# State-space and expert kernel: C spread by a DMA per state, three norms applied by ScalarE

## The chip, the cores and the metric

The kernel runs on one core of a Trainium2 chip. The metric is the time of one execution in device microseconds (us). The engines are named as the profile names them: PE is TensorE (PEld its weight loads), DVE is VectorE, ACT is ScalarE, POOL is GpSimd and SP is SyncE.

## The reference, cut to what matters

The input is 8 batches of 1024 tokens of 128 channels. Per batch the reference computes a state-space layer (Mamba), a mixture of experts, an attention-like layer, and the same mixture of experts again; each takes a layer-normed input and adds its result to the residual.

```
x = x + mamba(layernorm(x))        # 256 inner channels, 16 states
x = x + experts(layernorm(x))      # 8 experts, top 2, gelu
x = x + attention(layernorm(x))
x = x + experts(layernorm(x))

# in mamba, per token t, inner channel d and state n:
#   h[d,n] = exp(delta*A[n]) * h[d,n] + delta*B[t,n]*xs[d]
#   y[d]   = sum over n of h[d,n] * C[t,n]
# layernorm(x) = (x - mean) / sqrt(var + eps), over the 128 channels
```

B[t,n] and C[t,n] are scalars per token and state, the same for all inner channels. With the inner channels on the 128 partitions and the tokens along the free dimension, each needs a row of 1024 values that is the same on all partitions.

## The kernel before, in words

The work is a pipeline over batches, written out by hand for each engine. A step `i` (11 of them) does the state-space layer of batch `i`, the first experts (f = 0) of batch `i-1`, the attention of batch `i-2` and the second experts (f = 1) of batch `i-3`; it also prepares batch `i+1`. A step has eight slots, B0 to B3 and A0 to A3, and each engine runs through them in order. Slot s holds the states n = 2s and 2s+1 and one group of experts: f = 1 in the B slots, f = 0 in the A slots. Batches 0 to 7 have states, so the first eight steps carry them; the last three hold experts, attention and norms only.

**A state on DVE.** `times_b` (L807) multiplies du by row n of B, in two halves of 512 tokens; `scan` (L817) runs the recurrence, two instructions of 128x1024; `times_c` (L828) multiplies the result in place by row n of C, again in two halves. Each multiplies 128x2x512 elements. POOL then issues a DMA that adds the 1 MB of `hs` onto `ypost` (`sum_states`, L406). `hs` has two buffers, so `times_b` of a state waits for the sum of the state two before.

**B and C on all partitions.** `prep_high` (L491, ACT) and `prep_split` (L785, DVE) keep the 32 rows of B and C as a high and a low part in `bcs`. `spread` (L1105, PE) multiplies a selecting column by `bcs` and so writes a row of B or C, 512 tokens, to all partitions of a bank of PSUM. There are three `bc_bank`; a state has four uses (B in two halves, C in two halves). PE works a slot in 8 units and issues one spread per unit, one use ahead: use u waits until DVE has consumed use u-3.

**Experts.** A group is two experts by two halves of the tokens. In units 0 to 3 PE issues two `expert_in` each (L1141), ACT applies gelu to each result (L569, into `hid`); in units 4 to 7 PE issues `expert_out` (L1153), ACT scales it by the gate (`weigh_expert`, L562), POOL issues a DMA that adds it onto `xres` (L433). All go through three `ffn_bank` of PSUM. ACT loads the gelu table at each slot with experts (L647) and the exp/ln set after the gelus (L591). Between them ACT makes `dA` for each state (`decay`, L527).

**Norms.** For each of LN_FFN1, LN_ATT and LN_FFN2 DVE computes the statistics (`norm_stats`), ACT a reciprocal root (`norm_rsqrt`), DVE a Newton step (L743 to L746) and eight instructions that write the normalized tokens `fn` (`norm`, L850). PE transposes them (`turn_normed`, L1125). LN_FFN1 is made in slot B1 and transposed from B2 unit 0; LN_ATT is made at the end of B3 and transposed from A0 unit 0; LN_FFN2 is made in A2 and transposed from A2 unit 4. In step 9 the attention slots are shifted by three.

**Order around the change.** ACT runs `prep_high` for the first half of batch i+1 as its last work of B3, and DVE's first work in A0 is `prep_split`, which waits for it. PE computes `head_logits` in A0 unit 7, and DVE takes them (L899) right after the second `times_c` of A0. `piX` holds the tokens of the next batch until their norm is made in B0, and the attention's weights from A1 on. SP issues only the loads of tokens (L335, L342) and the stores of results (L348). POOL's own arithmetic is `gate_y` (L413), `add_bias` (L421) and the softplus of the next batch (L390, L395, L397).

## Time and profile before

| | |
|---|---|
| median of 3 runs | 2058.95 us (2058.64 to 2062.77) |
| the profiled execution | 2062.03 us |
| its span | 2060.3 us |
| mean granted clock of PE | 0.889 |
| busy PE / DVE / ACT / POOL | 1689.5 / 1606.8 / 1297.3 / 511.6 us |
| first and last scan | 81.0 and 1761.9 us |
| DMA queue of POOL (accumulates) | 201.35 MB, 51.8% of the 16 engines' span |
| DMA queue of SP | 15.34 MB, 2.6% |

The profiled execution took 1.7 us more than its span, and 3.1 us more than the median. The states lie between 81 and 1766 us; the stretches of that part named below are one batch of states each. A busy time adds the lengths of instructions, and those of one engine overlap a little (two `times_c` halves of 1.22 us take 2.35 us together). "A <- B" in a row of waits means that A's engine sat idle until B's instruction released it.

### The profile page before, as it was taken

How to read it: one execution, taken by the hardware profiler on the slowest of the kernel's cores; microseconds unless marked ns; L12 is line 12 of the kernel's file. 1: busy time of each engine (PE TensorE's matmuls, PEld its weight loads, DVE VectorE, ACT ScalarE, POOL GpSimd, SP SyncE). 2: the span in 40 equal slices, each digit the busy share in tenths (PEclk: the TensorE clock that was granted, in tenths of full speed). 3: DMA queues.
4: the chain of work that ended last, by engine and by line, in shares of the span. 5: the costliest groups of instructions: out<-in, count | busy, mean ns of one | idle time of the engine just before them, and what ended most of it. 6: DMA issues, size and time to landing. Idle time of an engine off the chain costs nothing. (4 is left out here: it accounts for less than half of the span.)

```text
span 2060.3 us, 21024 instructions
## 1 busy us (share of the span) xinstructions
PE 1689.5 (82%) x7218; PEld 1003.8 (49%) x7218; DVE 1606.8 (78%) x2247; ACT 1297.3 (63%) x2317; POOL 511.6 (25%) x445
## 2 busy tenths in 40 slices
PE   5464368866888999789987999799978998999987
PEld 2121133543454655554554655454555555676665
DVE  2799999889898988897889988997888999323220
ACT  1544425753657767576857677575857676676766
POOL 0001310350125213331225113331225222222212
PEclk9575568976889999999989999899989999999999
DMA  3155445664555757466656666465646776443334
GB/s 84 36 117 102 92 94 106 123 132 97 103 97 100 141 113 138 92 120 120 123 98 115 131 121 130 92 123 112 123 88 127 143 153 123 82 77 57 62 67 78
DMA packets 83674, 218.03 MB, mean 106 GB/s; under 512 B 7229, under 2 KB 33904, under 8 KB 67184
## 3 DMA queue, kind: packets, MB, share of 16 engines
q0 software_dynamic: 55296, 201.35, 51.8%
q1 hardware_dynamic: 28272, 15.34, 2.6%
q8 instruction: 58, 0.95, 0.2%
q14 instruction: 48, 0.39, 0.1%
HBM read 11.14 MB, written 4.19 MB: 7 GB/s over the span
## 5 line engine op out<-in xcount | busy, mean ns | idle before, releaser
L817 DVE TENSOR_TENSOR_SCAN hs<-dA,hs 128x1024 f32<-128x1024 f32 x256 | 607.6, 2415 | 3.1
L1141 PE MATMUL ffn_bank<-fnT,w1s 128*128 128x512 f32 x1024 | 546.9, 660 | 49.4 <-ACT hid L569 34.2
L1153 PE MATMUL ffn_bank<-w2s,hid 128*128 128x128 f32 x4096 | 525.5, 285 | 0.0
L1153 PEld LDWEIGHTS ffn_bank<-w2s,hid 128*128 128x128 f32 x4096 | 489.0, 196 | 54.5 <-issue 54.5
L1105 PE MATMUL bc_bank<-bcs,sel 64*128 64x512 f32 x512 | 279.7, 554 | 235.3 <-DVE hs L828 201.5
L569 ACT ACTIVATE hid<-ffn_bank 128x512 f32<-128x512 f32 x512 | 296.0, 597 | 187.3 <-PE ffn_bank L1141 185.8
L433 POOL DMA_DIRECT2D xres<-wout_tmp x256 | 243.1, 994 | 681.1 <-ACT wout_tmp L562 634.0
L562 ACT ACTIVATE wout_tmp<-ffn_bank,wt 128x128 f32<-128x128 f32 x1024 | 290.8, 380 | 141.7 <-PE ffn_bank L1153 138.2
L807 DVE TENSOR_TENSOR hs<-du,bc_bank 128x1024 f32<-128x1024 f32 x256 | 303.2, 1216 | 78.6 <-PE bc_bank L1105 77.7
L1105 PEld LDWEIGHTS bc_bank<-bcs,sel 64*128 64x128 f32 x512 | 104.0, 206 | 486.4 <-DVE hs L828 224.3
L406 POOL DMA_DIRECT2D ypost<-hs x128 | 117.2, 916 | 820.2 <-DVE hs L828 812.6
L828 DVE TENSOR_TENSOR hs<-hs,bc_bank 128x1024 f32<-128x1024 f32 x256 | 301.5, 1217 | 19.7 <-PE bc_bank L1105 15.6
L1141 PEld LDWEIGHTS ffn_bank<-fnT,w1s 128*128 128x128 f32 x1024 | 184.9, 201 | 269.9 <-issue 166.9
L527 ACT ACTIVATE dA<-delta,Aneg 128x2048 f32<-128x2048 f32 x128 | 256.4, 2011 | 22.3 <-DVE hs L817 12.2
L1075 PE MATMUL prep_bank<-xnT,tapw 128*128 128x512 f32 x256 | 135.4, 678 | 3.2 <-ACT ypost L479 2.3
L591 ACT ACT_TABLE_LOAD x85 | 109.1, 1283 | 2.3 <-PEq L1278 0.8
L479 ACT ACTIVATE ypost<-prep_bank,cols 128x512 f32<-128x512 f32 x32 | 22.0, 687 | 128.6 <-PE prep_bank L1075 128.6
L1075 PEld LDWEIGHTS prep_bank<-xnT,tapw 128*128 128x128 f32 x256 | 53.8, 219 | 71.0 <-issue 65.0
L485 ACT ACTIVATE zs<-prep_bank 128x512 f32<-128x512 f32 x32 | 19.1, 598 | 101.9 <-PE prep_bank L1083 101.9
L647 ACT ACT_TABLE_LOAD x64 | 82.1, 1283 | 1.1
L1092 PE MATMUL prep_bank<-ypost,xpw 128*128 128x512 f32 (+1 forms) x128 | 70.5, 679 | 9.8 <-ACT delta L501 5.1
L413 POOL TENSOR_TENSOR ypost<-ypost,zs 128x1024 f32<-128x1024 f32 x16 | 48.7, 3060 | 39.2 <-DMA ypost<-hs 39.2
(146 smaller groups left out, 1236.0 us busy)
## 6 DMA issues: line engine op xcount, KB each, us to landing
ypost<-hs POOLq DMA_DIRECT2D x128, 1024.0 KB, 7.1
xres<-wout_tmp POOLq DMA_DIRECT2D x256, 256.0 KB, 5.2
piX<-in_x SPq DMA_DIRECT2D x8, 512.0 KB, 6.5
xres<-in_x SPq DMA_DIRECT2D x8, 512.0 KB, 7.5
out<-xres SPq DMA_DIRECT2D x8, 512.0 KB, 3.2
w1s<-in_w SPq DMA_DIRECT2D x1, 1024.0 KB, 6.7
dA<-in_in_w SPq DMA_DIRECT2D x1, 256.0 KB
dA<-in_out_w SPq DMA_DIRECT2D x1, 128.0 KB
```

The lines of the kernel that those rows point to most:

```text
L406: nc.gpsimd.dma_start(ypost[q][:, :, :], hs[n % 2][:, :, :], accum_op=ALU.add).then_inc(hc_added, 16)
L433: nc.gpsimd.dma_start(xb[:, half(th), :], wout_tmp[v][:, :, :], accum_op=ALU.add).then_inc(xr_added[th], 16)
L527: nc.scalar.activation(dA[(n + q) % 3][:, :, :], delta[q][:, :, :], ACT.Exp, scale=Aneg[:, n:n + 1]).then_inc(dA_ready, 1)
L562: last = nc.scalar.activation(wout_tmp[v][:, tb, :], ffn_bank[u % 3][:, tb * C:(tb + 1) * C], ACT.Copy, scale=wt[f][:, th * QB + tb, e:e + 1])
L569: nc.scalar.activation(hid[:, u // FC, u % FC, :], ffn_bank[u % 3][:, :], ACT.Gelu).then_inc(ffn_free[u % 3], 1)
L807: nc.vector.tensor_tensor(hs[n % 2][:, :, cols], du[q][:, :, cols], bc_bank[u % 3][:, :].unsqueeze(1).to_broadcast([P, DH, BANK]), ALU.mul ...
L817: last = nc.vector.tensor_tensor_scan(h[:, dh, :], dA[(n + q) % 3][:, dh, :], h[:, dh, :], 0.0, ALU.mult, ALU.add)
L828: nc.vector.tensor_tensor(h[:, :, cols], h[:, :, cols], bc_bank[u % 3][:, :].unsqueeze(1).to_broadcast([P, DH, BANK]), ALU.mult).then_inc( ...
L1075: last = nc.tensor.matmul(prep_bank[:, :], tapw[:, tap, dh * P:(dh + 1) * P], xnT[:, th * BANK + tap:th * BANK + tap + BANK], start=(tap = ...
L1105: nc.tensor.matmul(bc_bank[u % 3][:, :], sel[r, j:j + 1].to_broadcast([2 * NBC, P]), bcs[r, th * BANK:(th + 1) * BANK], start=True, stop=T ...
L1141: nc.tensor.matmul(ffn_bank[u % 3][:, :], w1s[:, e, fc * P:(fc + 1) * P], fnT[f][:, th * BANK:(th + 1) * BANK], start=True, stop=True).the ...
L1153: last = nc.tensor.matmul(ffn_bank[u % 3][:, tb * C:(tb + 1) * C], hid[:, v, fc, tb * P:(tb + 1) * P], w2s[:, e, fc, :], start=(fc == 0), ...
```

## The change

C no longer goes through PE. ACT copies the raw 32 rows of B and C into the first 32 partitions of `piX`; SP stores the 16 rows of C to a DRAM tensor, and for each state issues one DMA that reads one row of 4 KB and writes it to all 128 partitions of one tile, `ctile`. `times_c` becomes one instruction of 128x2048, both of whose inputs lie in SBUF. The DMA for a state waits until `times_c` of the state before is done (`c_done`). B keeps its spread: two matmuls per state, issued at unit 3 (for state 2s+1) and at unit 7 (for state 2s+2), with two `bc_bank`; they wait for `times_b` of the state before. The bank set free goes to the experts, which get four; the order of the units becomes in, in, in, out, in, out, out, out, and `hid` shrinks from four to three buffers. `norm` on DVE ends with the bias -mean*r in one small instruction, and ACT writes `fn` with eight instructions that take scale and bias (`norm_apply`): at the end of B1, at the end of B3 ahead of `prep_high`, and in A2 after the third pair of gelus. SP's loads and stores are put among the per-state DMAs.

```diff
-        hid = sb("hid", [P, GE, FC, BANK])
+        hid = sb("hid", [P, GE - 1, FC, BANK])
+        ctile = sb("ctile", [P, T])
         piX = sb("piX", [P, T])
+        bc_raw = piX[0:NBC, :]
...
-        bc_bank = [ps(f"bc_bank{i}", [P, BANK]) for i in range(3)]
-        ffn_bank = [ps(f"ffn_bank{i}", [P, BANK]) for i in range(3)]
+        bc_bank = [ps(f"bc_bank{i}", [P, BANK]) for i in range(2)]
+        ffn_bank = [ps(f"ffn_bank{i}", [P, BANK]) for i in range(4)]
...
+        IN_USE, OUT_USE, GROUP_USES = (0, 2, 4, 7), (6, 9, 10, 11), 12
...
+            def store_c(b):
+
+                sp.wait_ge(c_raw, (b + 1) * TH)
+                if b >= 2:
+                    sp.wait_ge(c_in, 16 * NS * (b - 1))
+                sp.dma_start(c_rows[b % 2], bc_raw[NS:NBC, :]).then_inc(c_stored, 16)
+
+            def load_c(b, n):
+
+                if n == 0:
+                    sp.wait_ge(c_stored, 16 * (b + 1))
+                sp.wait_ge(c_done, NS * b + n)
+                sp.dma_start(ctile[:, :], c_rows[b % 2][n:n + 1, :].to_broadcast([P, T])).then_inc(c_in, 16)
...
+                for s, slot in enumerate(SLOTS):
+                    if slot == "A1" and has(i, 3):
+                        store(i)
+                    if slot == "A1" and has(i, -1):
+                        store_c(i + 1)
+                    if slot == "A2" and has(i, 0) and has(i, 1):
+                        load_residual(i)
+                    if slot == "A3" and has(i, -2):
+                        load(i + 2, i)
+                    if has(i, 0):
+                        load_c(i, 2 * s)
+                        load_c(i, 2 * s + 1)
...
-                pool.wait_ge(bc_free, 1 + BC_USES * b + 2 * TH * (n + 1))
+                pool.wait_ge(c_done, NS * b + n + 1)
...
+                if th == 0 and b > 0:
+                    act.wait_ge(xn_ready, b + 1)
+                nc.scalar.activation(bc_raw[:, th * BANK:(th + 1) * BANK], prep_bank[0:NBC, :], ACT.Copy).then_inc(c_raw, 1)
                 nc.scalar.activation(bcs[2 * NBC * q:2 * NBC * q + NBC, th * BANK:(th + 1) * BANK], prep_bank[0:NBC, :],
                                      ACT.Copy).then_inc(bc_hi, 1)
...
+            def norm_apply(i, k):
+
+                src = xres[(i - (1 if k == LN_FFN1 else 2)) % 3]
+                act.wait_ge(f_coef, norm_use(i, k) + 1)
+                for tb in range(TB):
+                    last = nc.scalar.activation(fn[:, tb, :], src[:, tb, :], ACT.Identity, scale=fr[:, tb:tb + 1],
+                                                bias=ft[:, tb:tb + 1])
+                last.then_inc(fn_ready, 1)
...
+            def gelu(i, f, g, v, fc):
+
+                u = IN_USE[v] + fc
+                if v == GE - 1 and fc == 0:
+                    act.wait_ge(ffn_full[OUT_USE[0] % 4], bank_full(i, f, g, OUT_USE[0]))
+                act.wait_ge(ffn_full[u % 4], bank_full(i, f, g, u))
+                nc.scalar.activation(hid[:, v % (GE - 1), fc, :], ffn_bank[u % 4][:, :],
+                                     ACT.Gelu).then_inc(ffn_free[u % 4], 1)
...
                 if th == 0 and has(i, -1):
-                    act.wait_ge(xn_ready, i + 2)
+                    act.wait_ge(c_stored, 16 * (i + 2))
...
                         among(q, i, slot, mslot, pair)
+                        if mslot == "A2" and m and pair == 2:
+                            norm_apply(i, LN_FFN2)
...
                     if experts:
                         weigh_expert(i, f, g, 3)
+                    if slot == "B1" and h:
+                        norm_apply(i, LN_FFN1)
+                    if mslot == "B3" and m:
+                        norm_apply(i, LN_ATT)
                     if slot == "B1" and p:
                         silu_set()
                         conv_silu(i + 1, 1 - q, 0)
...
             def times_c(b, q, n):
+                j = NS * b + n
                 h = hs[n % 2]
-                dve.wait_ge(scanned, NS * b + n + 1)
-                for th in range(TH):
-                    cols = slice(th * BANK, (th + 1) * BANK)
-                    u = 2 * TH * n + TH + th
-                    dve.wait_ge(bc_full, BC_USES * b + u + 1)
-                    nc.vector.tensor_tensor(h[:, :, cols], h[:, :, cols],
-                                            bc_bank[u % 3][:, :].unsqueeze(1).to_broadcast([P, DH, BANK]),
-                                            ALU.mult).then_inc(bc_free, 1)
+                dve.wait_ge(scanned, j + 1)
+                dve.wait_ge(c_in, 16 * (j + 1))
+                nc.vector.tensor_tensor(h[:, :, :], h[:, :, :], ctile[:, :].unsqueeze(1).to_broadcast([P, DH, T]),
+                                        ALU.mult).then_inc(c_done, 1)
...
-            def norm_stats(step, src):
+            def norm_stats(step, src, use):
+                if use > 0:
+                    dve.wait_ge(fn_ready, use)
...
                 newton(step, fr[:, :], fq[:, :], ft[:, :])
-                for tb in range(TB):
-                    last = nc.vector.tensor_scalar(fn[:, tb, :], src[:, tb, :], fmu[:, tb:tb + 1], fr[:, tb:tb + 1],
-                                                   ALU.subtract, ALU.mult)
-                last.then_inc(fn_ready, 1)
+                nc.vector.scalar_tensor_tensor(out=ft[:, :], in0=fmu[:, :], scalar=-1.0, in1=fr[:, :],
+                                               op0=ALU.mult, op1=ALU.mult).then_inc(f_coef, 1)
...
+            def spread(j):
+
+                b, n = j // NS, j % NS
+                if n == 0:
 
                     pe.wait_ge(prep_free, 1 + PREP_USES * b + P_RAW)
...
+                r = slice(2 * NBC * (b % 2), 2 * NBC * (b % 2 + 1))
+                for th in range(TH):
+                    u = TH * j + th
+                    pe.wait_ge(bc_free, max(u, 1))
+                    nc.tensor.matmul(bc_bank[u % 2][:, :], sel[r, n:n + 1].to_broadcast([2 * NBC, P]),
+                                     bcs[r, th * BANK:(th + 1) * BANK], start=True, stop=True).then_inc(bc_full, 1)
...
+                        if experts and unit in (0, 1, 2, 4):
+                            expert_in(i, f, g, (0, 1, 2, None, 3)[unit])
+                        if experts and unit in (3, 5, 6, 7):
+                            expert_out(i, f, g, (3, 5, 6, 7).index(unit))
                         chains(q, i, slot, mslot, unit)
-
+                        if unit == 3 and has(i, 0):
+                            spread(NS * i + 2 * s + 1)
+                        if unit == 7 and NS * i + 2 * s + 2 < NS * NB:
+                            spread(NS * i + 2 * s + 2)
```

The other hunks follow from these: index arithmetic for two and four banks, new semaphores, and the waits of `add_expert`, `weigh_expert`, `route_top` and the set-up transposes written with it.

## Rows read from the trace of the kernel before

**Rows 1.** Busy time by stretch: length, then busy time and (instructions) of each engine.

```profile
core 0: us, PE busy (x) PEld busy (x) DVE busy (x) ACT busy (x) POOL busy (x), PEclk, DMA share, GB/s
81.00:252.00 171.00, 81.34 (x128) 29.57 (x128) 166.25 (x132) 72.78 (x67) 29.35 (x19) 0.62 0.49 99
252.00:441.00 189.00, 145.34 (x505) 76.49 (x504) 168.11 (x180) 109.23 (x164) 47.69 (x37) 0.83 0.58 114
...
885.00:1117.00 232.00, 205.81 (x901) 123.30 (x900) 203.37 (x278) 159.12 (x289) 66.81 (x54) 0.93 0.61 117
...
1576.00:1766.00 190.00, 172.56 (x825) 109.50 (x824) 176.05 (x240) 125.86 (x242) 46.53 (x48) 0.96 0.71 136
1766.00:2060.00 294.00, 262.81 (x1497) 188.28 (x1495) 60.32 (x245) 208.88 (x477) 67.65 (x71) 0.96 0.39 69
```

**Rows 2.** Waits of the whole span: us in total, times, longest.

```profile
PE bc_bank L1105 <- DVE hs L828: 201.5, 69, 12.5
...
DVE hs L807 <- PE bc_bank L1105: 77.7, 42, 4.5
...
DVE pi L899 <- PE side_bank L1168: 43.9, 8, 6.8
...
DVE hs L828 <- PE bc_bank L1105: 15.6, 7, 3.1
```

**Rows 3.** Waits of VectorE in the stretch 885 to 1117.

```profile
DVE hs L807 <- PE bc_bank L1105: 15.1, 6, 4.5
DVE pi L899 <- PE side_bank L1168: 5.6, 1, 5.6
DVE hs L828 <- PE bc_bank L1105: 3.1, 1, 3.1
```

**Rows 4.** Timeline of TensorE: start, length, instruction.

```profile
912.50 0.49 PE L1105 MATMUL bc_bank<-bcs,sel 64*128 64x512 f32 x1
912.92 1.98 PE L1141 MATMUL ffn_bank<-fnT,w1s 128*128 128x512 f32 x4
```

**Rows 5.** Timeline of VectorE around the normalization of LN_FFN1.

```profile
922.57 2.14 DVE L850 TENSOR_SCALAR fn<-xres,fmu,fr 128x128 f32<-128x128 f32 x8
924.62 4.46 DVE L817 TENSOR_TENSOR_SCAN hs<-dA,hs 128x1024 f32<-128x1024 f32 x2
```

**Rows 6.** Timeline of ScalarE, end of the stretch with states.

```profile
1768.08 3.18 ACT L546 ACTIVATE xres<-xres,xscale 128x128 f32<-128x128 f32 x8
```

**Rows 7.** Timelines of VectorE, then of ScalarE, around the normalization of LN_ATT.

```profile
989.21 2.14 DVE L850 TENSOR_SCALAR fn<-xres,fmu,fr 128x128 f32<-128x128 f32 x8
991.80 0.68 DVE L785 TENSOR_TENSOR bcs<-prep_bank,bcs 32x512 fp32r<-32x512 f32 x1 [0.46 <-ACT bcs L491]
...
989.98 1.18 ACT L562 ACTIVATE wout_tmp<-ffn_bank,wt 128x128 f32<-128x128 f32 x4
991.19 0.58 ACT L491 ACTIVATE bcs<-prep_bank 32x512 fp32r<-32x512 f32 x1
```

**Rows 8.** One group of VectorE, then lines 828 and 817: ns min/median/max.

```profile
L795 DVE TENSOR_TENSOR du<-delta,ypost 128x2048 f32<-128x2048 f32 x8 | 18.2, 2269 | 0.0
...
L828 DVE TENSOR_TENSOR hs<-hs,bc_bank x256: 1209/1218/1224, 85.6 to 1765.3; 128x1024 f32<-128x1024 f32 x128
...
L817 DVE TENSOR_TENSOR_SCAN hs<-dA,hs x256: 2257/2280/6882, 81.0 to 1761.9; 128x1024 f32<-128x1024 f32 x128
```

**Rows 9.** Timelines of GpSimd, then of VectorE.

```profile
1092.71 6.40 POOL L397 TENSOR_TENSOR delta<-delta,soft 128x2048 f32<-128x2048 f32 x1
...
1094.81 2.35 DVE L828 TENSOR_TENSOR hs<-hs,bc_bank 128x1024 f32<-128x1024 f32 x2
```

**Rows 10.** Timeline of VectorE in batch 0: two states that follow each other.

```profile
116.04 2.35 DVE L828 TENSOR_TENSOR hs<-hs,bc_bank 128x1024 f32<-128x1024 f32 x2
118.31 2.34 DVE L807 TENSOR_TENSOR hs<-du,bc_bank 128x1024 f32<-128x1024 f32 x2
120.69 4.47 DVE L817 TENSOR_TENSOR_SCAN hs<-dA,hs 128x1024 f32<-128x1024 f32 x2
125.19 2.35 DVE L828 TENSOR_TENSOR hs<-hs,bc_bank 128x1024 f32<-128x1024 f32 x2
```

**Rows 11.** Transfers: the fp32 copies of 512 KB and the accumulates, issue to landing.

```profile
L342 SPq DMA_DIRECT2D xres<-in_x x7: 367/368/368, 250.2 to 1680.2; - x7
...
DMA to landing us min/median/max: 4.2/7.2/9.1
...
ypost<-hs POOLq DMA_DIRECT2D x128, 1024.0 KB, 7.1
```

**Rows 12.** Timeline of TensorE in the last slots.

```profile
2009.28 4.56 PE L1141 MATMUL ffn_bank<-fnT,w1s 128*128 128x512 f32 x10 [0.65 <-ACT hid L569]
```

114 lines of the change are left out of this document (49 added, 65 removed).

## The prediction

> **What bounds the kernel now.** I read the busy times by stretch first. In the middle of the run a batch of states takes about 230 us; DVE is busy for 203 of them and PE for 206, at a granted clock of 0.93 [rows 1]. Neither is full, so they must wait for each other, and the waits say how. Over the span PE waits 201.5 us for `times_c` to free a bank, and DVE waits 77.7 and 15.6 us for a spread of B or C, and 43.9 us for the head logits [rows 2]. In one stretch that is 15.1, 3.1 and 5.6 us of DVE [rows 3]. What is left, 232 - 24 = 208 us, is DVE's own work: DVE sets the end of each batch, and 24 us of each it loses to PE, whose progress is tied to it use by use. Batch 0 is DVE alone: 166 of 171 us busy [rows 1], states 9.15 us apart [rows 10]. After 1766 us there are no states, DVE is busy for 60 of 294 us and PE for 263: there the experts on PE set the time [rows 1].
>
> **PE gives up the spreads of C.** 256 of 512 spreads go. One costs PE the 0.42 us from its start to that of the next matmul [rows 4], so 256 x 0.42 = 108 us, 13 us a batch. PE's load falls below DVE's. Also, PE now waits for `times_b` only, at two places per slot, so it can run ahead by a scan and a `times_c`. The price on the path is DVE's waits for spreads, 77.7 + 15.6 = 93 us [rows 2]. They can go whole or not at all; I take three quarters, since PE loses the cause of its own waits too but is still the heavier engine in B2 (convolutions) and A0 (projections): **-70 us** (0 to -93).
>
> **Head logits.** The wait of 5.6 us [rows 3] comes once in each of five batches, 28 us. PE reaches A0 unit 7 earlier by its spreads, but its slot starts later (below). Half: **-14 us** (0 to -28).
>
> **The three norms.** DVE drops eight instructions, 924.62 - 922.57 = 2.05 us [rows 5], and adds one tiny one, some 0.15 us: -1.9 us each. LN_FFN1 does so in 7 batches and LN_FFN2 in 6 while DVE sets the pace: 13 x 1.9 = -25 us. ACT takes on eight instructions like those of `scale_x`, 3.2 us [rows 6]: 24 x 3.2 = 77 us on an engine with some 70 us free per batch, so its load is covered; its order is not. LN_ATT is applied ahead of `prep_high`, and that ahead of DVE's `prep_split`. Today ACT ends its last `weigh_expert` at 991.16, `prep_high` follows at 991.19 and DVE, done with its own norm at 991.3, goes on at 991.80 [rows 7]. With 3.2 us of norm and one more copy of 0.58 us between, DVE goes on 3.7 us later: 5 batches have both, +18 us, less 1.9 in the batch that has the norm alone. Together **-8 us** (-38 if no lateness shows; +15 if the other two norms give nothing).
>
> **`times_c` from SBUF.** One instruction of 128x2048 with both inputs in SBUF took 2269 ns [rows 8]; the two halves now take 118.31 - 116.04 = 2.27 us [rows 10], and the pitch of one long instruction is shorter by 0.05: 128 x 0.05 = -6 us. Against it stands POOL. `times_c` today reads one input from SBUF and one from PSUM, and in 256 instructions it never went beyond 1224 ns; the scan, with two in SBUF, has a median of 2280 and a maximum of 6882 ns [rows 8]. What stretches it is POOL's arithmetic, and `times_c` ran through such an instruction untouched [rows 9]. Over the 45 of POOL's tensor instructions the overlap with `times_c` adds up to 33 us, which the new form may lose. In [rows 9] part of it only moves: what stands behind it (L881) was held for 2 us anyway. I take 18, so **+12 us** (-6 to +27). The Trainium skill ("VectorE: DVE Perf Modes", the section on two Vector instructions with no wait between them) says the same of the cause: the second of two SBUF inputs is read through an interface shared with GpSimd. By it the whole overlap is at risk, and the sum would be 15 us worse.
>
> **C by DMA.** 128 transfers of 512 KB are new. Each starts when `times_c` of the state before ends and is wanted when the next `times_c` starts: 125.19 - 118.31 = 6.9 us later where two states follow with nothing between [rows 10]. No transfer of a 4 KB row to 128 partitions is in the trace. The nearest rows are loads of 512 KB: 4.2 us alone, 7.2 in the median, 9.1 at most, with accumulates of 7.1 us around [rows 11]. SP has little else to do and POOL needs time to issue, so C usually starts just ahead of the accumulate of the same state. Some 40 states have nothing or little between; at 7.2 us each loses 0.3, that is 12; at 4.2 nothing. **+10 us** (0 to +89, the rival below). The accumulate has 9.15 us before its buffer is wanted and 7.1 us to take; 512 KB of other traffic in between fits in what is left, barely. The Trainium skill ("DMA: Bandwidth & Descriptors", queues, rings and completion order) has a DMA engine drain a packet of some 9 to 17 descriptors from one ring before it turns to another. By that rule a C transfer that starts first would be through before the accumulate, this term would be 0 and the sum 10 us better; one that starts second would wait for all of the accumulate.
>
> **SP's other waits.** `store_c`, `store`, `load_residual` and `load` now stand among the C loads. Each waits for something that is past when SP comes to it (the second experts' adds of B3 before `times_c` of state 8, the attention's weights of A1 before A3), and each result is wanted a slot or more later: 0. ACT's `keep_pi` waits for `store_c`, which starts a state and more before it: 0. If that cover went, a store of this kind would cost its flight once a batch.
>
> **After 1766 us.** The fourth bank fills the 0.65 us for which PE waits in each slot [rows 12]: 16 slots, -10 us. Five norms stand in ACT's queue there: 3.2 + 1.15 of `weigh_expert` against 1.7 us of matmuls that PE has in hand, some 2 us each: +10. **0** (-10 to +12).
>
> **Sum.** -70 - 14 - 8 + 12 + 10 + 0 = -70 us. The profiled execution took 2062.0 us, so 1992; it stands 3.1 us above the median, so **1989 us** against the median. A measurement of this kernel can tell about 0.2% from no change.
>
> **Rivals.**
> *ScalarE holds PE* (chance 0.22). PE's wait for DVE becomes a wait for `norm_apply`, in B2 unit 0, A0 unit 0 and A2 unit 4; 19 of the norms lie before 1766 us. At 2.5 us each DVE gets 48 us back as waits for spreads: 2037 us. For it: ACT works in order, and gelus are queued behind the norm. Against: ACT is idle for 73 of 232 us [rows 1], and the fourth bank lets PE go on.
> *C comes late* (0.10, the slower side). If C falls in behind the accumulates, it lands 9.1 us after its start [rows 11] and misses 6.9 by 2.2. In a full batch six states have less than 2.2 us of other work before `times_c`: 2.2 x 2 + 1.4 x 2 + 1.0 + 1.1 = 9.3 us; in batch 0 eleven states are bare, 24 us. 24 + 7 x 9.3 = 89 in place of 10: 2068 us. It decides the sign from a landing at about 8.9 us on. For it: transfers that met an accumulate took that long, and accumulates fill over half of the DMA time. Against: C's head start.
> *All waits go* (0.13). -93 - 28 - 8 + 12 + 0 + 0 = -117: 1942 us. For it: after the change PE has 193 us of work per batch against DVE's 200.
> The forecast has 0.55.
>
> **Range and chances.** The range takes in the forecast, the first rival and the last with the bounds of the norms and of POOL around them, 1935 to 2050, and leaves out the late C. Faster by over 0.2%: 0.86, all of the first three cases but a tail of the bounds. Within 0.2%: 0.03. Slower: 0.11.
>
> **What would show it.** Right: DVE's waits for L1105 under 30 us in all; a batch in the middle of 210 to 216 us; the spread's line at 256 instructions; `times_c` at 2.27 us with maxima of 4 to 7 us; small waits of DVE for the DMA of `ctile`, in batch 0 above all; a wait of DVE for ACT's L491 copy of 4 to 6 us once a batch. Batch 0 stays at about 171 us or grows by a few. Wrong: a wait for `ctile` of 2 us and more in every bare state (the second rival); large waits of PE for `fn` and of DVE for spreads (the first); or batches of 195 us, by which PE was all that held DVE.

## The result and the profile after

The changed kernel takes 2109.27 us (median of 4, 2101.62 to 2112.25) against 2058.8 (4 runs): a ratio of 1.0237 [1.0206, 1.0268]. It is slower by 50 us, beyond the top of the range. Its profiled execution took 2101.62 us, 8 below its median and 39.6 above the profiled one of before, so every comparison of the two traces below shows some 10 us too little. One of e5's four executions below (its profiled one, 5120 us) and one of the kernel before beside e17 and e18 (2471 us) fell into a slower state; the figures here are of the others, so e5 stands at 2047.99 us where expectations say 2049, and its trace is not read.

The busy times by stretch come first again; the columns are those of [rows 1].

```profile
core 0: us, PE busy (x) PEld busy (x) DVE busy (x) ACT busy (x) POOL busy (x), PEclk, DMA share, GB/s
81.00:255.00 174.00, 68.90 (x98) 23.64 (x97) 167.27 (x117) 75.29 (x70) 29.30 (x19) 0.58 0.64 146
...
901.00:1132.00 231.00, 188.60 (x869) 122.10 (x870) 198.76 (x241) 168.87 (x318) 66.79 (x54) 0.91 0.72 153
...
1770.00:2099.00 329.00, 273.29 (x1532) 196.19 (x1530) 58.89 (x212) 223.83 (x529) 68.78 (x73) 0.95 0.36 65
```

Two things are to be seen. The full batch still takes 231 us, though PE is busy for 189 us of it where it was 206 [rows 1]: PE was relieved as planned, and the batch did not shrink. And the stretch without states, to which the prediction gave 0, grew from 294 to 329 us. From the start of the last scan (1761.9 us before, 1772.1 after) to the end of the span it is 298.4 us before and 327.2 after: **29 of the 39 us between the two spans lie behind the last state**, 10 among the states. This stretch is called the tail below.

The waits of the whole span (us in total, times, longest) say what stood still:

```profile
PE bc_bank L1162 <- DVE hs L866: 136.7, 46, 14.9
PE ffn_bank L1199 <- ACT hid L622: 101.7, 28, 12.7
DVE bcs L844 <- ACT bcs L532: 76.2, 14, 26.5
PE ffn_bank L1210 <- ACT wout_tmp L612: 71.2, 49, 2.5
ACT gap L590 <- DVE gap L932: 70.3, 9, 11.7
...
DVE hs L866 <- PE bc_bank L1162: 59.9, 33, 5.5
...
DVE pi L955 <- PE side_bank L1226: 41.9, 8, 7.3
...
DVE hs L866 <- DMA ypost<-hs: 17.4, 10, 3.3
```

DVE's waits for spreads were 77.7 + 15.6 = 93.3 us [rows 2] and are 59.9, with 17.4 us of waits for an accumulate that were not there before. The head logits' 43.9 [rows 2] are 41.9. PE has a new wait of 71.2 us: `expert_out` (L1210) for `weigh_expert` (L612). Restricted to the part with states (81 to 1774), DVE's own waits are:

```profile
DVE hs L866 <- PE bc_bank L1162: 59.9, 33, 5.5
DVE bcs L844 <- ACT bcs L532: 46.6, 12, 6.8
DVE pi L955 <- PE side_bank L1226: 27.3, 6, 6.7
DVE hs L866 <- DMA ypost<-hs: 17.4, 10, 3.3
DVE nrmi L947 <- ACT wsq L629: 7.7, 6, 1.4
```

The second and the last of them stood at 8.8 and at nothing in the same view of before:

```profile
DVE pi L899 <- PE side_bank L1168: 30.3, 6, 5.6
DVE bcs L785 <- ACT bcs L491: 8.8, 11, 2.4
```

So 33 + 3 us of waits went and 38 + 17 + 8 came. DVE's idle time in that part rose from 167 to 193 us (length less busy time), and its busy time fell only from 1518 to 1500: the norms' 41 us went, and other instructions grew by some 23 (GpSimd, below, and the small new one of each norm).

### The profile page after: what moved, and what is told of

Its sections match the earlier page's. It is cut to its first block and busy times, and to the rows that moved or that the text cites. A ratio compares the mean times of both kernels' runs of the same rounds, so it can differ in the third digit from the quotient of the medians.

```text
span 2099.3 us, 20660 instructions
## 1 busy us (share of the span) xinstructions
PE 1542.8 (73%) x6962; PEld 969.5 (46%) x6962; DVE 1584.0 (75%) x1951; ACT 1360.6 (65%) x2525; POOL 508.0 (24%) x445
## 5 line engine op out<-in xcount | busy, mean ns | idle before, releaser
L876 DVE TENSOR_TENSOR_SCAN hs<-dA,hs 128x1024 f32<-128x1024 f32 x256 | 599.3, 2382 | 3.1
L1210 PEld LDWEIGHTS ffn_bank<-w2s,hid 128*128 128x128 f32 x4096 | 509.6, 200 | 148.5 <-issue 148.3
L1210 PE MATMUL ffn_bank<-w2s,hid 128*128 128x128 f32 x4096 | 518.9, 283 | 71.2 <-ACT wout_tmp L612 71.2
L622 ACT ACTIVATE hid<-ffn_bank 128x512 f32<-128x512 f32 x512 | 287.0, 601 | 268.8 <-PE ffn_bank L1199 265.0
L1199 PEld LDWEIGHTS ffn_bank<-fnT,w1s 128*128 128x128 f32 x1024 | 192.9, 206 | 378.0 <-issue 187.1
L866 DVE TENSOR_TENSOR hs<-du,bc_bank 128x1024 f32<-128x1024 f32 x256 | 300.5, 1215 | 78.4 <-PE bc_bank L1162 59.9
L612 ACT ACTIVATE wout_tmp<-ffn_bank,wt 128x128 f32<-128x128 f32 x1024 | 286.6, 389 | 52.6 <-PE ffn_bank L1210 48.0
L885 DVE TENSOR_TENSOR hs<-hs,ctile 128x2048 f32<-128x2048 f32 x128 | 313.7, 2451 | 4.1
L1162 PE MATMUL bc_bank<-bcs,sel 64*128 64x512 f32 x256 | 112.5, 504 | 136.8 <-DVE hs L866 136.7
L1162 PEld LDWEIGHTS bc_bank<-bcs,sel 64*128 64x128 f32 x256 | 44.3, 204 | 204.8 <-DVE hs L866 140.1
L1148 PE MATMUL prep_bank<-ypost,xpw 128*128 128x512 f32 (+1 forms) x128 | 77.7, 739 | 41.9 <-ACT delta L542 20.8
L579 ACT ACTIVATE fn<-xres,ft,fr 128x128 f32<-128x128 f32 x192 | 76.9, 515 | 25.8 <-DVE ft L907 25.8
L1182 PE MATMUL side_bank<-ident,fn 128*128 128x128 f32 x192 | 33.3, 301 | 48.3 <-ACT fn L579 45.0
L844 DVE TENSOR_TENSOR bcs<-prep_bank,bcs 32x512 fp32r<-32x512 f32 x16 | 10.9, 682 | 76.3 <-ACT bcs L532 76.2
```

The lines of the kernel that those rows point to most:

```text
L612: last = nc.scalar.activation(wout_tmp[v][:, tb, :], ffn_bank[u % 4][:, tb * C:(tb + 1) * C], ACT.Copy, scale=wt[f][:, th * QB + tb, e:e + 1])
L622: nc.scalar.activation(hid[:, v % (GE - 1), fc, :], ffn_bank[u % 4][:, :], ACT.Gelu).then_inc(ffn_free[u % 4], 1)
L866: nc.vector.tensor_tensor(hs[n % 2][:, :, cols], du[q][:, :, cols], bc_bank[u % 2][:, :].unsqueeze(1).to_broadcast([P, DH, BANK]), ALU.mul ...
L876: last = nc.vector.tensor_tensor_scan(h[:, dh, :], dA[(n + q) % 3][:, dh, :], h[:, dh, :], 0.0, ALU.mult, ALU.add)
L885: nc.vector.tensor_tensor(h[:, :, :], h[:, :, :], ctile[:, :].unsqueeze(1).to_broadcast([P, DH, T]), ALU.mult).then_inc(c_done, 1)
L1162: nc.tensor.matmul(bc_bank[u % 2][:, :], sel[r, n:n + 1].to_broadcast([2 * NBC, P]), bcs[r, th * BANK:(th + 1) * BANK], start=True, stop=T ...
```

## Three readings of the new profile

**The late wait of LN_ATT.** VectorE, then ScalarE, at the end of B3 and the start of A0 (start, length, instruction; this answers to [rows 7]):

```profile
999.20 0.17 DVE L907 SCALAR_TENSOR_TENSOR ft<-fmu,fr 128x8 f32<-128x8 f32 x1
1006.16 0.68 DVE L844 TENSOR_TENSOR bcs<-prep_bank,bcs 32x512 fp32r<-32x512 f32 x1 [6.80 <-ACT bcs L532]
...
1000.87 1.18 ACT L612 ACTIVATE wout_tmp<-ffn_bank,wt 128x128 f32<-128x128 f32 x4
1001.87 3.22 ACT L579 ACTIVATE fn<-xres,ft,fr 128x128 f32<-128x128 f32 x8
1004.95 0.57 ACT L531 ACTIVATE piX<-prep_bank 32x512 f32<-32x512 f32 x1
1005.54 0.58 ACT L532 ACTIVATE bcs<-prep_bank 32x512 fp32r<-32x512 f32 x1
```

The instructions are as priced: eight of ACT in 3.22 us, then two copies. The wait is 6.80 us where 0.46 stood [rows 7]: 3.8 us more are the norm and the extra copy, 2.0 that DVE no longer fills the time with its own norm, and 0.5 is left over.

**The third `expert_out` of each slot.** TensorE in the last slots, with nothing but experts left (answers to [rows 12]), and ScalarE beside it:

```profile
2066.84 1.95 PE L1210 MATMUL ffn_bank<-w2s,hid 128*128 128x128 f32 x16
2070.23 3.81 PE L1210 MATMUL ffn_bank<-w2s,hid 128*128 128x128 f32 x32 [1.45 <-ACT wout_tmp L612]
2073.88 5.37 PE L1199 MATMUL ffn_bank<-fnT,w1s 128*128 128x512 f32 x12
...
2067.65 1.28 ACT L644 ACT_TABLE_LOAD   x1
2068.95 2.17 ACT L612 ACTIVATE wout_tmp<-ffn_bank,wt 128x128 f32<-128x128 f32 x8
```

The units are in, in, in, out, in, out, out, out; with twelve uses over four banks in turn, the first `expert_out` is use 6 on bank 2 and the third is use 10, on bank 2 again. It waits for `weigh_expert` of the first. On ACT that stands behind the last gelu, which needs a matmul issued after the first `expert_out`, and behind the table load of 1.28 us. So four banks did not fill the gap of 0.65 us; they made one of 1.45 us, and each of the last three slots takes 15.7 us where it took 14.9. The 71.2 us in the waits above are this, over the span; 48.8 of them lie among the states, where their removal changes next to nothing (e4, below).

**GpSimd holds `times_c`.** One `times_c` and GpSimd's softplus beside it; then the durations (ns min/median/max) of L885, and what L379's transfers took to land:

```profile
420.92 6.60 DVE L885 TENSOR_TENSOR hs<-hs,ctile 128x2048 f32<-128x2048 f32 x1
427.44 2.34 DVE L866 TENSOR_TENSOR hs<-du,bc_bank 128x1024 f32<-128x1024 f32 x2
...
420.51 4.84 POOL L433 TENSOR_TENSOR soft<-soft,du 128x2048 f32<-128x2048 f32 x1
425.44 6.47 POOL L435 TENSOR_TENSOR delta<-delta,soft 128x2048 f32<-128x2048 f32 x1
...
L885 DVE TENSOR_TENSOR hs<-hs,ctile x128: 2284/2292/6601, 86.1 to 1774.4; 128x2048 f32<-128x2048 f32 x128
...
DMA to landing us min/median/max: 3.3/4.3/5.8
```

GpSimd's instruction ended at 420.51 + 4.84 = 425.35, `times_c` at 427.52, 2.17 us later, about its usual 2.29: it moved next to nothing before GpSimd was done. `times_b` at 427.44, which takes an input from PSUM, ran its 2.34 us through the next one of GpSimd. Even a DVE instruction of 128x8 is held: L932, usually 0.17 us, took 5.08 beside 4.82 of GpSimd at 1097.9. Summed over all of DVE's instructions, the time beyond the median of each line and form is 80 us before and 105 after, 20 of it on `times_c`. The Trainium skill ("SBUF — State Buffer", SBUF: two separate sides) calls the pair of ports that the two engines share an exclusive lock, held for a whole instruction by whichever starts first; a DVE operation with two SBUF inputs takes part when GpSimd's reads SBUF. These rows agree with that: GpSimd's began 0.41 us before `times_c`.

## The experiments

18 kernels in five groups; the kernels of a group share a chip and the runs of the kernel before. "Changed" is the kernel after the change.

| kernel | us, median | ratio to before, 95% |
|---|---|---|
| changed | 2109.27 | 1.0237 [1.0206, 1.0268] |
| e1 changed, norms back on DVE | 2081.15 | 1.0107 [1.0092, 1.0122] |
| e2 changed, `prep_high` ahead of LN_ATT | 2106.04 | 1.0228 [1.0208, 1.0247] |
| e3 before, norms on ACT | 2099.52 | 1.0187 [1.0164, 1.0211] |
| e4 changed, other bank order | 2071.03 | 1.0061 [1.0044, 1.0078] |
| e5 e4, norms back on DVE | 2047.99 | 0.9942 [0.992, 0.9964] |
| e6 e5, C on PE through two banks | 2305.78 | 1.1187 [1.1154, 1.1219] |
| e7 e5, one transfer of C per batch | 2045.14 | 0.9929 [0.9913, 0.9946] |
| e8 e4, LN_FFN2 on DVE | 2080.12 | 1.0096 [1.0075, 1.0116] |
| e9 e4, LN_FFN2 alone on ACT | 2044.41 | 0.9921 [0.99, 0.9941] |
| e10 e9, both routing exponentials later | 2054.38 | 0.9972 [0.9959, 0.9985] |
| e11 before, the same | 2065.95 | 1.0029 [1.0015, 1.0044] |
| e12 changed, the same | 2096.93 | 1.0184 [1.0159, 1.0209] |
| e13 e9, each spread of B twice | 2051.03 | 0.995 [0.9934, 0.9966] |
| e14 e9, one routing exponential later | 2054.32 | 0.9961 [0.9945, 0.9976] |
| e15 e9, softplus sums nearly left out | 1973.37 | 0.9572 [0.955, 0.9593] |
| e16 before, the same | 2001.35 | 0.9708 [0.9681, 0.9735] |
| e17 e9, softplus sums on DVE | 1995.74 | 0.9686 [0.9671, 0.9702] |
| e18 before, the same | 2024.95 | 0.9834 [0.9817, 0.9852] |

### Norms and banks: e1 to e4

The two losses suspected are the norms on ScalarE and the order of the expert banks. e1 puts DVE's eight instructions of `norm` back and drops `norm_apply`.

```diff
-                nc.vector.scalar_tensor_tensor(out=ft[:, :], in0=fmu[:, :], scalar=-1.0, in1=fr[:, :],
-                                               op0=ALU.mult, op1=ALU.mult).then_inc(f_coef, 1)
+                for tb in range(TB):
+                    last = nc.vector.tensor_scalar(fn[:, tb, :], src[:, tb, :], fmu[:, tb:tb + 1], fr[:, tb:tb + 1],
+                                                   ALU.subtract, ALU.mult)
+                last.then_inc(fn_ready, 1)
```

> The changed kernel (2109 us) with the three norms written by VectorE again; C by DMA, two B banks, four expert banks and the new unit order stay. If ScalarE's norm work is the main loss (it sits in front of the gelus and of prep_high), 2060 to 2078 us, the wait of DVE for prep_high falls from 76 to about 40 us and TensorE's wait for fn vanishes. If the new unit order and its bank map is the main loss, only 5 to 15 us come back (2094 to 2104) and the last three slots keep their pitch of 15.7 us. If C by DMA is the main loss (GpSimd holds times_c, accumulates land later), the time stays at 2100 or more.

Measured 2081.15, 28 us less than the changed kernel, with a tail of 311 us in its profiled execution where 327 stood: the norms cost 28 us here, some 16 of them behind the last state. DVE's waits for `bcs` fell from 76.2 to 47.2 us. e3 makes the opposite edit, the norms on ACT in the kernel before, in the same three places as in the change (end of B1, end of B3, third pair of A2):

> The kernel before (2059 us) with the three norms written by ScalarE and nothing else. If the norms are the main loss: 2080 to 2100 us, and the last 300 us grow by 15 or more. If they are harmless by themselves: 2050 to 2065.

2099.52, +41 us: the norms alone lose more in the old kernel, 11 us until the last scan and 17 behind it in its profiled execution. e2 leaves the norms and swaps two lines at the end of B3:

```diff
-                    if mslot == "B3" and m:
-                        norm_apply(i, LN_ATT)
                     if slot == "B3" and p:
                         prep_high(i + 1, 1 - q, 0)
+                    if mslot == "B3" and m:
+                        norm_apply(i, LN_ATT)
```

> The changed kernel with one swap on ScalarE at the end of slot B3: prep_high first, the LN_ATT norm after it. If the norm in front of prep_high costs what DVE's wait shows (6 us once a batch in five batches), 20 to 35 us come back (2075 to 2090). If TensorE then waits for fn at A0 unit 0 instead and DVE waits for its spread of B, under 10 us.

2106.04, 3 us less, within the noise and not the 20 to 35 expected. DVE's waits for `bcs` over the span did not fall either (us in total, times, longest):

```profile
DVE bcs L844 <- ACT bcs L532: 75.7, 13, 27.6
```

With the swap `fn` comes 1.15 us later, the two copies of `prep_high`, and PE's wait for it rose from 45.0 to 50.9 us. That what costs is ACT's 3.2 us more at the end of the slot, and not which of two results comes first, fits e1, e2 and e8; it is argued, not shown. e4 keeps the order of the units and only names other banks, so that the third `expert_out` takes a bank that a gelu has freed:

```diff
+        place, used, BANKS = [0, 1, 2, 3], [0] * 4, []
+        for _ in range(2 * NB * GROUPS):
+            bank_of = [place[k] for k in (0, 1, 2, 3, 0, 1, 2, 3, 0, 1, 3, 0)]
+            counts = []
+            for k in bank_of:
+                counts.append(used[k])
+                used[k] += 1
+            BANKS.append((bank_of, counts))
+            place = [place[k] for k in (2, 1, 3, 0)]
```

> The changed kernel with the same unit order, but a rotating map of the four expert banks, so that the third expert_out goes to the bank that a gelu of the fourth expert_in has freed and not to the one that waits for the first weigh_expert. If that bank is the loss: TensorE's 71 us of waits of expert_out for weigh_expert vanish, the pitch of the last three slots goes from 15.7 to under 14.9 us, and the time falls by 15 to 35 us (2075 to 2095). If ScalarE's order holds everything anyway, under 8 us.

2071.03, 38 us less. TensorE's timeline at the same place in a slot as above:

```profile
2021.09 5.52 PE L1224 MATMUL ffn_bank<-w2s,hid 128*128 128x128 f32 x48
2026.44 5.37 PE L1213 MATMUL ffn_bank<-fnT,w1s 128*128 128x512 f32 x12
```

All 48 matmuls follow each other, a slot takes 14.1 us, and the tail falls from 327 to 291 us. The full batches do not move (226 to 233 us in both), nor does the time from the first to the last scan (1690.5 us, and 1692.0 in e4). The term and its place are shown. Against the kernel before, whose slot took 14.9 us, the fourth bank is thus a gain of 0.8 us a slot in this order and a loss of 0.8 in the order of the change.

### What is left of the change: e5 to e8

e5 is both repairs, the bank order of e4 and the norms of e1.

> The changed kernel with both repairs: the rotating bank map (alone 38 us back) and the norms on VectorE (alone 28 us back). If the two losses are separate, 2109 - 38 - 28 = 2043 us, below the kernel before (2058). If they are one chain (ScalarE behind its queue at the end of a slot), the second repair brings under 12 us: 2060 to 2070.

2047.99. The two repairs add up, 61 of 38 + 28 us. What is left of the change, C's new way, B's new schedule and the fourth bank, is worth 10 us (0.9942). From here two kernels ask what C's way costs. In e7 SP loads the row of C once per batch:

```diff
                 if n == 0:
                     sp.wait_ge(c_stored, 16 * (b + 1))
-                sp.wait_ge(c_done, NS * b + n)
-                sp.dma_start(ctile[:, :], c_rows[b % 2][n:n + 1, :].to_broadcast([P, T])).then_inc(c_in, 16)
+                    sp.wait_ge(c_done, NS * b)
+                    sp.dma_start(ctile[:, :], c_rows[b % 2][n:n + 1, :].to_broadcast([P, T])).then_inc(c_in, 16)
```

> The same as e5_banks_dve_norms with one C transfer per batch: the other 15 are left out, so states 1 to 15 are multiplied by the row of state 0. times_c keeps its form with two inputs in SBUF. If the 64 MB of transfers cost time through the accumulates (DVE's 17 us of waits for them, GpSimd's 75), 8 to 25 us less than e5. If they are covered, within 5 us of e5.

2045.14: fifteen of sixteen transfers are worth 3 us, less than the two intervals can tell apart. DVE's waits for accumulates are gone from its trace, and 50.3 us of waits for spreads stand in it (59.9 in the changed kernel, 42.1 in e1): one wait takes the place of another.

**Where e5's 10 us lie.** A row each of DVE's scan (ns min/median/max, first and last start in us) in the changed kernel, e1, e7 and e9; the kernel before has 81.0 to 1761.9 [rows 8].

```profile
L876 DVE TENSOR_TENSOR_SCAN hs<-dA,hs x256: 2257/2278/7318, 81.6 to 1772.1; 128x1024 f32<-128x1024 f32 x128
```

```profile
L870 DVE TENSOR_TENSOR_SCAN hs<-dA,hs x256: 2257/2278/7334, 84.4 to 1768.4; 128x1024 f32<-128x1024 f32 x128
```

```profile
L884 DVE TENSOR_TENSOR_SCAN hs<-dA,hs x256: 2257/2277/6512, 85.2 to 1764.3; 128x1024 f32<-128x1024 f32 x128
```

```profile
L886 DVE TENSOR_TENSOR_SCAN hs<-dA,hs x256: 2258/2278/7321, 81.8 to 1760.3; 128x1024 f32<-128x1024 f32 x128
```

From the first to the last scan it is 1680.9 us before, 1690.5 in the changed kernel, 1684.0 in e1, 1679.1 in e7 and 1678.5 in e9. The spans are 2060.3, 2099.3, 2079.5, 2043.7 and 2041.4 us, so the tails are 298.4, 327.2, 311.1, 279.4 and 281.1. e7 has the tail of e5, since no row of C is loaded there: it is 19 us shorter than before, and there is no spread of C in it. Among the states, where 256 spreads were taken out, these kernels differ from the one before by -2 to +3 us. **The gain of e5 is the fourth bank's and the new unit order's in the tail; C's new way gave nothing among the states that these traces can tell from zero.**

e6 brings C back to PE as before, but through the two banks that B has now (the spreads one use ahead, `times_c` in two halves), without the transfers:

> The same as e5_banks_dve_norms, but C goes through TensorE again, one spread per unit, on the two B banks; no C transfers. The difference to e5 is what the way of C is worth. If C by DMA helps (TensorE is 13 us a batch lighter and DVE waits less for it), this one is 15 to 50 us slower than e5. If the DMA way gives back what it saves (GpSimd holds times_c, accumulates land later), within 10 us of e5. If the DMA way is a loss, faster than e5 by over 10.

2305.78, 258 us more than e5. It tells less than was hoped: PE waits 389.8 us for `times_c` to free a bank, DVE 209.0 us for spreads of B and 36.2 for those of C. Four uses per state need more than two banks, so the number prices the banks, not C's work on PE. That both C and the fourth expert bank don't fit is a part of the change that the prediction had not weighed; the kernel before had three.

e8 is e4 with LN_FFN2 back on DVE, to see which of the norms loses:

> The rotating bank map (2071 us) with LN_FFN2 alone written by VectorE; ScalarE keeps LN_FFN1 and LN_ATT. If the norm between the gelus of A2 is the costly one (it holds the fourth pair and TensorE's unit 4), 10 to 20 us less (2051 to 2061). If the two at the ends of B1 and B3 cost (they hold the gelu table, the gelus and prep_high), under 6 us less.

2080.12, 9 us slower than e4 by the medians (the two intervals just touch), the opposite of what was expected. Of the three norms LN_FFN2, which stands among the gelus of A2, seems to gain on ACT; the losers are LN_FFN1 and LN_ATT, at the ends of slots, as e9 confirms against e4.

### One norm on ACT, and the routing: e9 to e12, e14

e9 follows from e8: the bank order, LN_FFN2 alone on ACT.

> The rotating bank map; ScalarE writes LN_FFN2 alone, VectorE writes LN_FFN1 and LN_ATT. All three on VectorE gave 2049 us, all on ScalarE 2071, FFN2 alone on VectorE 2080. If LN_FFN2 among the gelus is a gain and the two at slot ends are the loss: 2036 to 2044. If the three only act together: 2050 to 2070.

2044.41, 0.9921: 27 us better than e4, and 4 better than e5, which is within the intervals. What stands out in its profile is the top-2 routing: ACT's exponential (`route`) waits for DVE's `gap`, 83.7 us over the span, and gelus are queued behind it. e10 moves both exponentials behind the gelus of their slot, e11 and e12 do so in the kernel before and in the changed one, and e14 moves only the one of A3:

```diff
-                    if mslot == "A3" and m:
-                        route(i, 1)
                     if experts:
                         nc.scalar.preload_act_table(ACT.Gelu)
...
                     if slot == "B3" and h:
                         route(i, 0)
+                    if mslot == "A3" and m:
+                        route(i, 1)
```

> The same as e9_ffn2_on_act_only with the two routing exponentials later in ScalarE's order: in A3 behind the gelus, in B3 behind the second weigh_expert. If the lead that TensorE and ScalarE gained is lost in ScalarE's waits for VectorE's gap (70 to 92 us, up to 14 each, with the gelus queued behind them): 15 to 40 us less than e9, and the waits for gap fall under 20 us. If VectorE's own chain of scans sets the batch, within 5 us.

> The kernel before (2058 us) with the same move of the two routing exponentials alone. ScalarE's waits for gap were 12 us there, since it had no lead: within 5 us of before if the move only matters with the lead; 10 us or more less if it is a plain improvement that has nothing to do with the change.

> The changed kernel (2109 us) with the same move of the two routing exponentials alone. If these waits are a third loss beside the bank map and the norms: 2070 to 2095. If the norms on ScalarE and the banks hold everything anyway: 2100 or more.

> e9_ffn2_on_act_only with the routing exponential of A3 alone behind the gelus; the one of B3 stays. If the 12 us for which ScalarE and then TensorE stand still in A3 once a batch hold the batch: 10 to 40 us less (2005 to 2034). If they are slack that VectorE's scans cover: within 5 us.

e10 and e14 are 8 to 10 us slower than e9, e11 is 4 to 6 us slower than before, and only e12 is faster (12 us). The wait in ACT's queue was visible and cost nothing where the rest was in order. Why its removal costs 10 us was not found; by the traces the loss lies among the states.

### What holds a batch at 230 us: e13, e15, e16

In every kernel so far but e6 a full batch (3 to 6) took 222 to 236 us, whatever PE had to do. e13 is e9 with each spread of B issued twice into its bank, 256 matmuls more:

```diff
+                    nc.tensor.matmul(bc_bank[u % 2][:, :], sel[r, n:n + 1].to_broadcast([2 * NBC, P]),
+                                     bcs[r, th * BANK:(th + 1) * BANK], start=True, stop=True)
                     nc.tensor.matmul(bc_bank[u % 2][:, :], sel[r, n:n + 1].to_broadcast([2 * NBC, P]),
                                      bcs[r, th * BANK:(th + 1) * BANK], start=True, stop=True).then_inc(bc_full, 1)
```

> e9_ffn2_on_act_only (2044 us) with every spread of B issued twice, so that TensorE has again the 256 matmuls that C took. If the lighter TensorE loses to a lower granted clock (batches 3 to 6 have 196 us at the lower level against 111 before): the time at the lower level falls and the kernel stays within 5 us or gets faster. If TensorE's work is on the path: 20 to 60 us slower (half to all of 108 us).

2051.03, 7 us more. These are four full batches (3 to 6) of before, changed, e9 and e13, one row each, columns as above:

```profile
659.00:1576.00 917.00, 818.32 (x3599) 491.24 (x3599) 806.33 (x1092) 631.33 (x1147) 266.78 (x216) 0.94 0.61 116
```

```profile
667.00:1588.00 921.00, 745.99 (x3472) 478.52 (x3472) 791.17 (x944) 663.92 (x1254) 262.47 (x216) 0.91 0.72 152
```

```profile
669.00:1578.00 909.00, 747.30 (x3472) 476.46 (x3472) 804.15 (x1000) 640.91 (x1190) 262.19 (x216) 0.89 0.73 154
```

```profile
669.00:1578.00 909.00, 759.21 (x3600) 496.21 (x3600) 804.03 (x1007) 638.16 (x1184) 263.01 (x215) 0.92 0.73 155
```

And PE's spreads alone in the same stretch, in e9 and in e13 (busy time of PE and count, clock, DMA):

```profile
669.00:1578.00 909.00, 47.29 (x128) 0.89 0.73 154
```

```profile
669.00:1578.00 909.00, 78.31 (x256) 0.92 0.73 155
```

A second spread right behind the first adds (78.31 - 47.29) / 128 = 0.24 us, not the 0.42 of the prediction. So e13 adds an estimated 62 us of spreads to the whole kernel where the expectation had 108, and PE's busy time among the states grows by 47 us, where the change had cut it by 153 (1383 to 1230). In this kernel PE's load is nearly off the path. The run prices load alone: the second spread takes no further bank and waits for nothing more, so what the coupling of PE and DVE through the banks cost in the kernel before is not tested by it.

The granted clock is 0.94, 0.91, 0.89 and 0.92: it is the mean of stretches at the two levels, 2.4 and 1.2 GHz. The time at the lower one in these batches is 111 us before, 160 in the changed kernel, 196 in e9 and 140 in e13. The spreads of e13 take 31 us more than those of e9, and PE as a whole only 12: its other matmuls took 19 us less. The 7 us are thus the net of more work and a higher clock.

e15 and e16 cut the three sums by which GpSimd makes the softplus of the next batch to 8 of the 1024 tokens, in e9 and in the kernel before:

```diff
-                nc.gpsimd.tensor_tensor(soft[:, :, :], soft[:, :, :], du[q][:, :, :], ALU.subtract).then_inc(pool_prep, 1)
+                nc.gpsimd.tensor_tensor(soft[:, :, 0:8], soft[:, :, 0:8], du[q][:, :, 0:8], ALU.subtract).then_inc(pool_prep, 1)
```

> e9_ffn2_on_act_only with GpSimd's three softplus sums cut to 8 tokens of 1024 (the rest of these sums is left out). They hold VectorE for some 80 of its 110 us of stretched instructions. If the hold is on the path: 40 to 80 us less. The price of the way of C is the difference to what the same cut saves in e16: 15 us or more if times_c in SBUF makes the hold worse, under 8 if it only moves it.

> The kernel before with the same cut of GpSimd's softplus sums. VectorE's stretched instructions are 88 us there, some 65 of them by these sums. 30 to 65 us less than 2058 if the hold is on the path.

-71 us in e9 and -58 in the kernel before, and batches of 212 to 222 us. GpSimd's sums are on the path: DVE's time beyond the medians falls from 104 to 18 us in e9 and from 80 to 17 in the kernel before. The 13 us between the two gains (12 by the ratios, and some 8 either way by their intervals) are put down to `times_c`, which with both inputs in SBUF can be held and with one in PSUM was not: never over 1224 ns [rows 8]. Of its 20 us of hold 8 go with the sums; the other 12 stay beside GpSimd's remaining arithmetic.

### The sums on DVE: e17 and e18

The three sums are then made by DVE itself, in A2, in e9 and in the kernel before:

```diff
+            def soft_sums(b, q):
+                dve.wait_ge(soft_ready, b + 1)
+                nc.vector.tensor_tensor(delta[q][:, :, :], delta[q][:, :, :], du[q][:, :, :], ALU.add).then_inc(pool_prep, 1)
+                prep_one(b, q)
+                dve.wait_ge(soft_one, b + 1)
+                nc.vector.tensor_tensor(soft[:, :, :], soft[:, :, :], du[q][:, :, :], ALU.subtract).then_inc(pool_prep, 1)
+                dve.wait_ge(pool_prep, 2 * b + 2)
+                nc.vector.tensor_tensor(delta[q][:, :, :], delta[q][:, :, :], soft[:, :, :], ALU.add).then_inc(delta_ready, 1)
...
-                        prep_one(i + 1, q1)
+                        soft_sums(i + 1, q1)
```

> e9_ffn2_on_act_only (2044 us) with the three softplus sums done by VectorE itself in A2 (three instructions of 128x2048, 2.27 us each, 7 batches: 48 us more work) in place of GpSimd, whose sums held it for 71 us in all (e15). If the hold is worth what e15 showed: 2044 - 71 + 48 = 2021 us, 2012 to 2032. If the three in a row, each with a wait, hold up TensorE and ScalarE in A2: 2040 or more.

> The kernel before with the same move. By e16: 2059 - 58 + 48 = 2049 us, 2040 to 2058, so a gain smaller than in e17 by about the 13 us that times_c in SBUF added to the hold.

1995.74 and 2024.95, both better than expected: -49 and -36 us, though DVE has 48 us of work more. GpSimd's and DVE's groups show it. First GpSimd in e9 (busy us, mean ns), then DVE's scan there and in e17 with the new sums:

```profile
L449 POOL TENSOR_TENSOR delta<-delta,soft 128x2048 f32<-128x2048 f32 x7 | 37.2, 5315 | 0.5
L447 POOL TENSOR_TENSOR soft<-soft,du 128x2048 f32<-128x2048 f32 x7 | 36.1, 5150 | 0.0
L442 POOL TENSOR_TENSOR delta<-delta,du 128x2048 f32<-128x2048 f32 x7 | 33.9, 4845 | 0.0
...
L886 DVE TENSOR_TENSOR_SCAN hs<-dA,hs 128x1024 f32<-128x1024 f32 x256 | 594.8, 2365 | 3.0
```

```profile
L891 DVE TENSOR_TENSOR_SCAN hs<-dA,hs 128x1024 f32<-128x1024 f32 x256 | 572.4, 2277 | 3.1
...
L863 DVE TENSOR_TENSOR soft<-soft,du 128x2048 f32<-128x2048 f32 x7 | 16.0, 2292 | 0.2
L865 DVE TENSOR_TENSOR delta<-delta,soft 128x2048 f32<-128x2048 f32 x7 | 16.0, 2291 | 0.2
...
L860 DVE TENSOR_TENSOR delta<-delta,du 128x2048 f32<-128x2048 f32 x7 | 16.0, 2283 | 0.0
```

GpSimd takes 107 us for what DVE does in 48, and holds DVE for most of it: DVE is busy for 1607.2 us in e9 and for 1568.3 in e17, 39 less with 48 us of work added. A rival stands beside the hold, that the sums are ready sooner: ACT waits 22.0 us in e9 for GpSimd's `delta`, and in e17, where DVE makes it, for no `delta`. DVE's scans waited for nothing in either (3.0 and 3.1 us idle, the last figure of their rows), so it isn't DVE's direct wait; an indirect share was not separated. e17 is the fastest kernel of the study, 3.1% [2.98%, 3.29%] faster than the one before; e18 gives a little over half of that without any part of the change. Of the 28 us between their two spans, 17 lie in the tail (281 against 298 us) and 15 among the states (1625.7 against 1640.7), and 4 are lost before the first scan: with the sums off GpSimd C's new way does give something there, as it does in e15 against e16 (12 us).

## Why the prediction was wrong

Its sum was -70 us and the result is +50. Point by point:

| step of the prediction | predicted | measured | by |
|---|---|---|---|
| spreads of C off PE, and head logits | -70 and -14 | about -11 together | e9 among the states, with the next two rows taken out |
| `times_c` from SBUF | +12 | -7 + 13 | pitch of 2.35 and 2.29 us; e15, e16 |
| C by DMA | +10 | +3, not clear of noise | e7 |
| three norms | -8 (and +10 behind the last state) | +28 | e1 |
| fourth bank for the experts | -10 | +13 against three banks, +38 against e4's order | the tails of e1 and before, 311.1 and 298.4 us; e4 |

The first row is an estimate. e9 is 2.4 us shorter than before from the first to the last scan; less 13, plus 7, less 3, that is -11. The terms were measured in different kernels, each to a few us, and e9 also has LN_FFN2 on ACT. The rows add up to +39, which is what the two traces differ by; the medians differ by 50. Repairing the last two gave 61 us (e5): the 28, the 13, and 19 that the fourth bank gains in e4's order (tails of e7 and before).

**The step that failed first: "DVE sets the end of each batch, and 24 us of each it loses to PE".** The first half held and the second did not. A wait of DVE for PE was read as time that a lighter PE gives back. Of the 93 us of waits for spreads, 33 went, and 25 came for accumulates (17.4) and for ACT's `wsq` (7.7) in the same batches; 60 stayed, with PE 17 us per batch less busy. The head logits' waits went from 30.3 to 27.3 us. In time the relief was about nothing: 1684.0 us among the states in e1, where the norms are on DVE as before, against 1680.9, and 1678.5 in e9. e13 agrees as far as it goes: 62 us of spreads put back are worth 7. The forecast's test was there in its own words, batches of 210 to 216 us, and they took 227 to 233. "They can go whole or not at all; I take three quarters" had nothing but plausibility behind it. GpSimd's hold on DVE is a part of what sets a batch, as e15 shows. What else holds the 227 us of a batch in e9, where DVE is busy for 201, is not settled, and with it stays open why PE's relief came back as other waits.

**The step that failed second: "The fourth bank fills the 0.65 us", -10.** The sign was right for an order that was not in the change: with e4's map the last slots take 0.8 us less than with three banks, and the tail of e7 is 19 us shorter. With the banks in turn the slots take 0.8 us more, and the tail of e1 is 13 us longer. The new bank was counted as room, and the new order of the units was not followed use by use. Done on paper it takes a line: uses 6, 9, 10, 11 on banks 2, 1, 2, 3, and the third `expert_out` needs what stands behind ACT's table load. The tail's growth of 29 us is this 13 and the norms' 16.

**The norms.** The two terms were right in kind: the instructions cost what was said, and LN_ATT's wait came in the place foretold, 6.8 us, somewhat over the 4 to 6 asked for. The gain of 25 us did not come for LN_FFN1, whose eight instructions stand in ACT's queue at the end of B1; by e8 and e9 only LN_FFN2 seems to gain, 4 to 9 us. The first rival, ScalarE holding PE, had this mechanism, with 48 us as its price; the part of it that is true costs 28 to 41 (e1, e3), and its time of 2037 was built on a relief that did not exist.

**`times_c`.** Right: the form takes 2292 ns in the median, the hold shows with a maximum of 6601, and its cost of about 13 us, less 7 for the shorter pitch, is near the 18 and 6 taken. By the Trainium skill ("VectorE: DVE Perf Modes", two Vector instructions with no wait between them) the second of two SBUF inputs goes through an interface shared with GpSimd, from which the prediction put the whole overlap of 33 us at risk: the cause agrees, and 20 us were lost on these instructions.

**The late C.** Refuted: the transfers land in 4.3 us in the median and 5.8 at most, under the 6.9 at hand, and DVE never waited for `ctile`. It's the accumulates that pay. Their median is 8.9 us where it was 7.1 [rows 11], and with 9.15 us between states DVE waits 17.4 us for them. The Trainium skill ("DMA: Bandwidth & Descriptors", queues, rings and completion order) has a DMA engine drain a packet of one ring before it turns to the next. By the prediction's reading of it a transfer of C that starts first is through early, and these landings agree: C's is issued before the accumulate in every state, by 0.27 us in the median. What it costs the second was left out of the sum; by e7 it is 3 us of time, within the noise. The rival that ended slower had the sign of the result, by luck: nothing of its mechanism is in the trace.

Batch 0 is as foretold: 173.1 us where 171.5 stood. Nothing in SP's queue of stores and loads showed as a wait.

## What to carry to other kernels

A wait for an engine says that the two are coupled, not that a lighter engine gives the time back: before pricing a relief, double the load in question once, and see what it costs; that tests the load, and not the order in which the engines wait for each other's banks. Compare lengths of the stretch where the change acts, and not the whole time: here a gain of 10 us lay where the thing to be priced did not run. When a buffer is added or the order of its uses changes, write down for each use which release it waits for and what stands ahead of that release on its engine; a table load is part of that queue. And look for arithmetic on GpSimd beside a VectorE that sets the pace: here its cost on VectorE (87 us of busy time) was larger than doing it there (48).

## What was not expected of the hardware

- GpSimd's sums held DVE for more than they spared it: taking 107 us of them away and adding 48 us to DVE made the kernel 49 us faster (e17), and the kernel before 36 (e18). The expectations had 12 to 32 and up to 19; why e17's gain is more than the 39 us by which DVE's busy time fell was not traced further.
- The granted clock fell as PE was spared: 0.94, 0.91, 0.89 in the same four batches as the spreads of C, and then the waits for banks and two norms on ACT, went. It was 0.92 with the second spreads added (e13), and the other matmuls took 19 us less there.
- 512 KB written to 128 partitions from one row of 4 KB land in 3.3 to 5.8 us beside 1 MB accumulates, whose median goes from 7.1 to 8.9 us.

Not tried: C's new way alone, with the old order of the experts and its four buffers of `hid`. Its price is known only from the stretch with states in e1, e7 and e9 and the terms around it.
